# A fused block on eight cores: who issues two kinds of DMA, which engine normalises, when the fills go, in which banks the last chunks work, and in what order

## What was changed

SyncE's `save` and `max_rows` DMAs are issued by ScalarE. The middle chunks' normalisation moves from ScalarE to GpSimd, in the first stage (chunks 2 to 4) and in the last (0 to 2). The fills become four pairs of DMAs in SyncE's planned list, the last two copied from tile 3. The weights' chain keeps its 13 steps, with the factor of the activations needed from step 6 instead of 4. Attention ends with tiles 4 and 7 instead of 7 and 4; the last chunks are cut anew, and the last two have banks of their own. Priorities change, and with them the order on every engine.

```diff
...
     ("b_normed", "ACT", 0.08, 0.4, None), ("b_zT", "PE", 0.1, 0.2, TAKE), ("b_zT_copy", "ACT", 0.17, 0.107, FREE),
     ("b_qk", "PE", 0.1, 0.6, TAKE), ("b_p1", "ACT", 0.17, 0.214, None), ("b_m1", "PE", 0.1, 0.15, None),
     ("b_p2", "ACT", 0.17, 0.214, None), ("b_m2", "PE", 0.1, 0.15, None), ("b_p3", "ACT", 0.17, 0.214, FREE),
-    ("save", "SP", 0.38, 0.0, None)]
+    ("save", "ACT", 0.42, 0.0, None)]
 VALUES = [("b_v", "PE", 0.0, 0.3, TAKE), ("b_v_copy", "ACT", 0.17, 0.107, FREE)]
 LAST = [("t_onT", "PE", 0.05, 0.2, TAKE), ("t_onT_copy", "ACT", 0.17, 0.107, FREE), ("t_proj", "PE", 0.05, 0.25, TAKE),
         ("t_x2", "DVE", 0.15, 0.135, FREE)] + [("t_" + s, *rest) for s, *rest in FFN] + [
...
 
 
 HOP, OWN_HOP = 0.13, 0.06
-DMA_LAG = dict(save=2.6, load=2.8, max_rows=2.3, store=2.0)
+DMA_LAG = dict(save=2.6, load=2.8, max_rows=2.3, store=2.0, fill=5.0)
 PE_LAG = 0.17
 OVERLAP = dict(DVE=0.06, ACT=0.08, Pool=0.03, PE=0.0, SP=0.0)
 TOP_UNITS, EXP_BANKS, GROUPS_KEPT, OUTPUTS_KEPT = 2, 2, 4, 2
...
 
 WEIGHTS_AT, WT_AT, TANH_AT, VALUES_AT = 4.3, 8.3, 4.3, 4.3
 X_AT = [3.3, 4.9, 7.5, 8.5, 9.5]
-URGENT = [60.0, 40.0, 20.0, 10.0, 0.0]
-URGENT_WEIGHTS = 45.0
-URGENT_LAST = [0.0, 0.0, 0.0, 0.0, 0.0]
-ENGINES_AT = dict(DVE=3.3, Pool=3.9, PE=3.6, ACT=3.9, SP=13.0)
+URGENT = [387.0, 248.3, 77.0, 36.1, -4.5]
+URGENT_WEIGHTS = 272.8
+URGENT_LAST = [-2.3, -111.3, 100.0, 196.6, -186.9]
+ENGINES_AT = dict(DVE=3.3, Pool=3.9, PE=3.6, ACT=3.9, SP=6.9)
 
 FIRST_CHUNKS = [(0, 1), (1, 1), (2, 2), (4, 2), (6, 2)]
 FIRST_BANKS = ["misc", "exp0", "exp1", "misc", "misc"]
-FIRST_ON_ACT, LAST_ON_ACT = (2, 3, 4), (0, 1, 2)
-ATTENTION = [0, 1, 2, 3, 5, 6, 7, 4]
-LAST_CHUNKS = [(0, 2), (2, 2), (5, 1), (6, 2), (4, 1)]
-SOONER = {}
+FIRST_NORMED_BY = ["DVE", "DVE", "Pool", "Pool", "Pool"]
+LAST_NORMED_BY = ["Pool", "Pool", "Pool", "DVE", "DVE"]
+ATTENTION = [0, 1, 2, 3, 5, 6, 4, 7]
+LAST_CHUNKS = [(0, 2), (2, 2), (5, 2), (7, 1), (4, 1)]
+LAST_BANKS = ["misc", "misc", "misc", "top0", "top1"]
+SOONER = {"products": 6.9, "top": -26.7, "o_norm": 34.1, "fill": -39.6, "maxT": 35.4, "load": 48.9,
+           "save": 31.7, "pv": 1.4, "b_v_copy": 8.4, "back": 58.6, "split": 56.2, "o_recip": 39.9, "scores": 27.8, "o_copy": -10.2}
+
+FILLS = [(1, 1), (2, 2), (4, 2), (6, 2)]
+FILLED_FROM = [0, 0, 3, 3]
 
 
 class Plan:
...
             after = [self.step(name, n, engine, fixed + each * size, after, bank, use, least)]
         return after
 
-    def normalised(self, steps, on_dve):
-
-        if not on_dve:
+    def normalised(self, steps, engine):
+
+        if engine == "ACT":
             return steps
-        return [(s, "DVE", 0.1, 0.23, None) if s.endswith("normed") else (s, *rest) for s, *rest in steps
+        fixed, each = dict(DVE=(0.1, 0.23), Pool=(0.1, 0.45))[engine]
+        return [(s, engine, fixed, each, None) if s.endswith("normed") else (s, *rest) for s, *rest in steps
                 if not s.endswith("nmr")]
 
     def in_turn(self, steps):
...
         for n in range(SPLIT_STEPS):
             last = [self.step("weight_split", n, "DVE", 0.28, last, "top1", FREE if n == 1 else None)]
         weights = last
-        self.also("weight", 4, ("act_factor", FACTOR_STEPS - 1))
+        self.also("weight", 6, ("act_factor", FACTOR_STEPS - 1))
         self.step("wT", 0, "PE", 0.85, [], "top0", TAKE, least=WT_AT)
         self.step("wT_copy", 0, "ACT", 0.6, [("wT", 0)], "top0", FREE)
         last = []
...
         for n in range(PARTS):
             last = [self.step("bias_row", n, "ACT", 0.22, last)]
         for c, (i0, n) in enumerate(self.first):
-            steps = self.normalised(FIRST, c not in FIRST_ON_ACT)
+            steps = self.normalised(FIRST, FIRST_NORMED_BY[c])
             self.chain(steps, c, n, FIRST_BANKS[c], [], X_AT[c])
             for name, *_ in steps:
                 self.nodes[name, c]["urgent"] = URGENT[c]
...
             zeros = self.step("values_zero", c, "ACT", 0.52 * n, [], least=VALUES_AT)
             ones = self.step("values_one", c, "Pool", 0.15, [zeros])
             self.chain(VALUES, c, n, FIRST_BANKS[c], [("b_p3", c), ones])
+        for g, (i0, n) in enumerate(FILLS):
+            self.step("fill", g, "SP", 1.8, [("load", (1, PARTS))] if FILLED_FROM[g] else [], least=6.9)
+        fill_of = {i: g for g, (i0, n) in enumerate(FILLS) for i in range(i0, i0 + n)}
         tops, exps, groups = [], [], []
         for order, i in enumerate(self.attention):
             t = i % self.per_batch
             heads, width = self.bank_heads(i), (t + 1) * P
             cols = heads * width
             for u in range(self.top_units(i)):
-                ready = [("load", (i, PARTS)), *weights, ("wT_copy", 0)] + tops[-TOP_UNITS:][:1] * (len(tops) >= TOP_UNITS)
+                ready = [("fill", fill_of[i])] if i else []
+                ready += [("load", (i, PARTS)), *weights, ("wT_copy", 0)] + tops[-TOP_UNITS:][:1] * (len(tops) >= TOP_UNITS)
                 made = self.step("products", (i, u), "PE", BANKS_EACH * (cols + heads * P) * 0.00043, ready)
                 tops.append(self.step("top", (i, u), "DVE", 0.15 + BANKS_EACH * cols / 960, [made]))
             last = [tops[-1]]
...
                 last = [self.step("split", (i, part), "Pool", 0.21, last)]
             last = [self.step("maxT", i, "PE", 0.08, last, "misc", TAKE)]
             last = [self.step("maxT_copy", i, "ACT", 0.27, last, "misc", FREE)]
-            last = [self.step("max_rows", i, "SP", 0.76, last)]
+            last = [self.step("max_rows", i, "ACT", 0.76, last)]
             per_group = self.units(i) // NG
             for g in range(NG):
                 for u in range(per_group * g, per_group * (g + 1)):
...
             last = [self.step("o_recip", i, "DVE", 0.25, last)]
             last = [self.step("o_norm", i, "DVE", 0.28, last, "misc", FREE)]
         for c, (i0, n) in enumerate(self.last):
-            steps = self.normalised(LAST, c not in LAST_ON_ACT)
-            self.chain(steps, c, n, "misc", [("o_norm", i) for i in range(i0, i0 + n)])
+            steps = self.normalised(LAST, LAST_NORMED_BY[c])
+            ready = [("o_norm", i) for i in range(i0, i0 + n)]
+            if LAST_BANKS[c] != "misc":
+                ready += tops[-TOP_UNITS:]
+            self.chain(steps, c, n, LAST_BANKS[c], ready)
             for name, *_ in steps:
                 self.nodes[name, c]["urgent"] = URGENT_LAST[c]
         for name, *_ in FIRST:
...
 
         def lag(node, follower):
             engine = nodes[node]["engine"]
-            if engine == "SP":
+            if node[0] in DMA_LAG:
                 return DMA_LAG[node[0]]
             if engine == "PE":
                 return PE_LAG + (0.0 if nodes[follower]["engine"] == "PE" else HOP)
...
         series = [sb(f"series{n}", [P, NB + 1]) for n in range(2)]
         factor = sb("factor", [P, NB + 1])
         inv_factor = sb("inv_factor", [P, NB + 1])
-        w_amax, w_floor, w_pow2, w_unit, w_inv, w_scale = [sb(f"w_{n}", [P, NB]) for n in ("amax", "floor", "pow2", "unit", "inv", "scale")]
+        w_amax, w_floor, w_pow2, w_inv, w_half, w_scale = [sb(f"w_{n}", [P, NB]) for n in ("amax", "floor", "pow2", "inv", "half", "scale")]
         w_tmp = [sb(f"w_tmp{n}", [P, D]) for n in range(4)]
         act_factor = factor[:, NB:NB + 1]
         act_inv_factor = inv_factor[:, NB:NB + 1]
...
         consts_set, deltas_loaded, ffn_w_loaded, weights_loaded, bias_loaded = [
             ctx.enter_context(nc.semaphore(n))
             for n in ("consts_set", "deltas_loaded", "ffn_w_loaded", "weights_loaded", "bias_loaded")]
-        tanh_done, fills_set, early_filled, late_filled = [
-            ctx.enter_context(nc.semaphore(n)) for n in ("tanh_done", "fills_set", "early_filled", "late_filled")]
+        tanh_done, fills_set = [ctx.enter_context(nc.semaphore(n)) for n in ("tanh_done", "fills_set")]
+        filled = [ctx.enter_context(nc.semaphore(f"filled{g}")) for g in range(len(FILLS))]
 
         x_loaded, saved = [[ctx.enter_context(nc.semaphore(f"{name}{c}")) for c in range(len(plan.first))]
                            for name in ("x_loaded", "saved")]
         loaded, max_rows = [[ctx.enter_context(nc.semaphore(f"{name}{i}")) for i in range(TILES)]
                             for name in ("loaded", "max_rows")]
+
+        fill_of = {i: g for g, (i0, n) in enumerate(FILLS) for i in range(i0, i0 + n)}
 
         def chunk(step, c):
             i0, n = (plan.last if step.startswith("t_") or step == "store" else plan.first)[c]
...
             for c, (i0, n) in enumerate(plan.first[2:], 2):
                 sp.dma_start(x_in[:, i0:i0 + n, :], x_tiles[:, i0:i0 + n, :]).then_inc(x_loaded[c], 16)
 
-            sp.wait_ge(fills_set, 2)
-            for tiles, filled in ((slice(1, 2), early_filled), (slice(2, TILES), late_filled)):
-                k = tiles.stop - tiles.start
-                for stack in (q_stack, k_stack):
```

(71 more changed lines are left out.)

## The program it belongs to

```python
def _L0_ffn_ref(x, weight, bias, delta_w, delta_act):   # FP4 in blocks of 32 for x and weight
    x_q = mxfp4_pseudo_quant(x, delta_act)
    w_q = mxfp4_pseudo_quant(weight, delta_w.reshape(-1, 1))
    return jnp.einsum('bsd,od->bso', x_q, w_q) + bias
# attention: 16 heads of 8, causal, T = 512, D = 128, x is (16, 512, 128), all f32
x = x + 0.5 * ffn(layernorm(x))
x = x + attn(layernorm(x)) @ Wo.T
x = x + 0.5 * ffn(layernorm(x))
```

## The kernel as it stood

| what | value |
|---|---|
| time, median of 3 runs | 154.23 us (153.21 to 154.41) |
| time of the profiled execution | 154.44 us |
| its span, slowest core (core 3) | 152.9 us |
| spans of the 8 cores | 149.2 to 152.9 us |
| busy TensorE matmul, VectorE, ScalarE, GpSimd | 107.9, 99.6, 78.7, 45.8 us |
| share of the chain that ended last: TensorE, issue, VectorE, DMA, ScalarE, SyncE's queue | 51%, 12%, 9%, 8%, 7%, 7% |

### Profiler output for the unedited kernel

The page is one execution under the profiler, slowest core; times in us unless marked ns, Lnnn a source line. Parts: engine busy times, 40 slices in busy tenths (PEclk is TensorE's granted clock), DMA queues, the critical chain, the costliest instruction groups (busy, mean ns, idle before and its releaser), DMA issues.

```text
span 152.9 us, 4396 instructions; the slowest of 8 cores (149.2 to 152.9 us)
## 1 busy us (share of the span) xinstructions
PE 107.9 (71%) x1379; PEld 75.7 (50%) x1379; DVE 99.6 (65%) x269; ACT 78.7 (51%) x173; POOL 45.8 (30%) x119
## 2 busy tenths in 40 slices
PE   0021378488855937999999999999798787955232
PEld 0010246255544625665877777777576565733021
DVE  4799996800991852489985967896835770226870
ACT  3773327444315525538555767676778968620010
POOL 7662222400207201511313132353434212602200
PEclk9999999758999997799999999999999999995555
DMA  2588888645464663226400000000000000110001
GB/s 39 144 195 173 171 173 169 129 134 174 107 193 117 174 155 94 76 43 185 119 2 10 3 0 8 4 0 4 5 8 2 4 2 4 34 39 0 17 0 51
DMA packets 12278, 11.33 MB, mean 74 GB/s; under 512 B 7504, under 2 KB 10320, under 8 KB 12256
## 3 DMA queue, kind: packets, MB, share of 16 engines
q1 hardware_dynamic: 11968, 11.05, 29.3%
q10 hardware_dynamic: 288, 0.00, 0.1%
HBM read 5.64 MB, written 2.10 MB: 51 GB/s over the span
## 4 chain that ended last, share of the span: by engine, by line
PE 51%; issue 12%; DVE 9%; DMA 8%; ACT 7%; SPq 7%; POOL 2%; POOLq 1%; ACTq 0%; DVEq 0%
PE exp L835 16%; PE pv L835 12%; PE top L835 12%; PE misc L835 6%; SPq L471 4%; DMA q_stack<-max_T 3%; ACT probs L634 3%; PE misc L975 3%; DMA qk_scratch<-qk_parts 3%; DMA delta<-L_ffn_delta_w 2%; SPq L466 2%; ACT qk_parts L565 1%; PE misc L983 1%; POOL b_rstd L528 1%; ACT zT L565 1%
## 5 line engine op out<-in xcount | busy, mean ns | idle before, releaser
L812 DVE TENSOR_REDUCE neg_max<-top 128x2 f32<-128x768 f32 (+3 forms) x44 | 47.6, 1122 | 21.4 <-PE top L835 21.2
L634 ACT ACTIVATE probs<-exp 128x512 f32<-128x512 f32 (+1 forms) x88 | 45.2, 557 | 23.1 <-PE exp L835 22.6
L835 PE MATMUL exp<-q_stack,k_stack 128*128 128x128 bf16 x320 | 29.3, 223 | 9.5 <-DMA q_stack<-max_T 6.3
L543 POOL TENSOR_SCALAR_AFFINE_SELECT probs<-probs 128x512 f32<-128x512 f32 x32 | 20.1, 636 | 48.7 <-ACT probs L634 48.6
L835 PEld LDWEIGHTS exp<-q_stack,k_stack 128*128 128x128 bf16 x320 | 19.7, 98 | 19.0 <-issue 16.8
L835 PE MATMUL top<-k_stack,q_stack 128*128 128x512 bf16 (+3 forms) x128 | 27.4, 302 | 1.0 <-DMA k_stack<-qk_scratch 0.7
L835 PE MATMUL pv<-probs,values 128*32 128x128 f32 x640 | 23.1, 278 | 1.1 <-POOL probs L543 0.7
L835 PE MATMUL top<-causal,ident_bf 128*128 128x128 bf16 (+2 forms) x88 | 21.6, 246 | 0.0
L835 PEld LDWEIGHTS pv<-probs,values 128*32 128x32 f32 x640 | 16.2, 111 | 4.8 <-issue 3.1
L835 PEld LDWEIGHTS top<-k_stack,q_stack 128*128 128x128 bf16 x128 | 11.4, 98 | 8.2 <-issue 3.2
L835 PEld LDWEIGHTS top<-causal,ident_bf 128*128 128x128 bf16 x88 | 8.7, 98 | 0.4
(11 more groups left out here) (125 smaller groups left out, 159.6 us busy)
## 6 DMA issues: line engine op xcount, KB each, us to landing
q_stack<-qk_scratch SPq DMA_DIRECT2D x8, 288.0 KB
k_stack<-qk_scratch SPq DMA_DIRECT2D x24, 96.0 KB
q_stack<-q_stack SPq DMA_DIRECT2D x1, 1344.0 KB
k_stack<-k_stack SPq DMA_DIRECT2D x1, 1344.0 KB
qk_scratch<-qk_parts SPq DMA_DIRECT2D x3, 384.0 KB, 3.9
x_in<-L_attn_x SPq DMA_DIRECT2D x3, 128.0 KB, 2.9
qk_scratch<-qk_parts SPq DMA_DIRECT2D x2, 192.0 KB, 4.6
out<-x_in SPq DMA_DIRECT2D x3, 128.0 KB, 1.8
```

The lines of the kernel that those rows point to most:

```text
L543: G.affine_select(out=own, in_=own, compare_op=ALU.is_ge, fill=0.0, base=0, pattern=[[0, HG], [1, P]], channel_multiplier=-1).then_inc(don ...
L634: nc.scalar.activation(probs[:, group % GROUPS_KEPT, start:start + width], EXP[scores.index(n) % len(EXP)][:, 0:width], ACT.Exp, scale=SCALE)\
L812: V.tensor_reduce(neg_max[:, i, heads[0]:heads[0] + BANKS_EACH * len(heads)], by_bank[:, :, 0:len(heads) * width].rearrange("p b (h k) -> ...
L835: return nc.tensor.matmul(out, lhsT, rhs, start=start, stop=True, skip_group_check=True)
```

## Forecast, written ahead of the run

First feed-forward stage bounds until about 37 us, then SyncE's queue, TensorE to 115 us, TensorE and ScalarE by turns, lastly a serial chain. Gains 4 + 4 + 1 - 2 = 7 us: 147.2 us, between 141.5 and 153.

## On the chip

Slower: a run takes 6.2% more time than it did.

The changed kernel took 163.94 us (median of 4 runs, 162.22 to 164.40) against 154.30 us for the kernel before on the same chip. The ratio is 1.062, 95% interval 1.053 to 1.072. The profiled execution took 164.37 us, and its slowest core (core 2) has a span of 162.8 us.

The account below looks back on a forecast made before the run.

Parts of the forecast that it names:

- maxima leave by ScalarE, past the load issues: In attention, maxima sent by ScalarE pass load issues between 43.5 and 52.7 us; 4 of TensorE's 6.3 us waits return.
- The strongest case against a gain: Loads and fills set attention's start, nothing back; eight issues stall exponentials 6.4 us: 156.6 us; over 1% slower had 0.07.
- ScalarE's issues, 2 us lost: Eight maxima issues on ScalarE, near 0.89 us each, lie on the path where TensorE and ScalarE alternate: 2 us lost.
- The tail, 4 us back: In the last 13 us, own banks and tile 4 ahead of 7 give 3.5, VectorE steps 1.5, less 1: 4 us.
- The start, 1 us back: Weights' chain, saves that don't queue behind loads, and later fills together give 1 us.

## Afterwards

### Why the prediction was wrong

**What was predicted.** 147.2 us, 4.6% faster: 4 us from row maxima that leave by ScalarE's queue, 4 us in the tail, 1 us at the start, less 2 us for ScalarE's issues. Measured: 163.94 against 154.30 us, ratio 1.062 (1.053 to 1.072).

**The step that failed: "maxima leave by ScalarE, past the load issues ... I expect 4 of the 6.3 us back".** It took TensorE's wait for the maxima as the price of SyncE's queue, and took the DMAs' own time as given. The wait grew from 6.3 to 9.9 us, because the fills, whose move stood in the sum as a small gain, within 1 us, are the main cause of the measured outcome. The change takes 1.8 MB of copies out of 16 to 28 us, where the DMA engines now move only 18 GB/s and no other work waits for them, and puts them at 40 and 59 us, where loads and maxima decide when attention starts. With the late fills alone added to the kernel before, it took 164.61 us against 154.10 us beside it (ratio 1.066, 1.053 to 1.079), and TensorE waited 9.9 to 11.4 us for maxima on every core, where it waited 2.1 to 6.3 us before. On the middle core (the median of the eight spans, averaged over the runs) the late fills cost 7.9 us, and the whole change 8.3 us. With the fills alone put early again in the changed kernel, the one run that can be compared took 156.13 us against 155.35 us for before, and the wait was 2.8 to 4.3 us on every core.

**The trace of before had less than 4 us to give.** The forecast read the stretch from the first maxima's issue at 43.51 us to the second's at 52.74 us as time behind load issues. But ScalarE had the maxima ready to send only at 42.4 and 50.9 us, when these copies ended (timeline of before):
```profile
42.16 0.27 ACT L565 ACTIVATE max_T<-misc 48x128 bf16<-48x128 bf16 x1 [0.97 <-PE misc L937]
50.66 0.27 ACT L565 ACTIVATE max_T<-misc 48x128 bf16<-48x128 bf16 x1
```
So they stood in SyncE's queue for 1.1 and 1.8 us, 2.9 us in all. The second maxima's wait ended with a DMA of 5.34 us, not with an issue, which hinted at the DMA engines' load. After, this DMA took 8.81 us. The slowest core was a poor sample too: the other seven waited 2.1 to 3.6 us for maxima in all, not 6.3 us.

**The strongest case against a gain,** as the forecast put it, named loads and fills as what sets the start of attention, but gave that a price of zero (no gain) and put the loss on ScalarE's issues. The runs showed the reverse.

**ScalarE's issues, 2 us lost: over-sized.** From the copy of tile 1's attention output to that of the last tile it is 66.2 us before and 66.3 us after on the slowest cores, with eight issues of 0.73 to 1.36 us in ScalarE's queue. With saves and maxima issued by SyncE again the kernel took 163.66 us, ratio 1.055 (1.050 to 1.060), which overlaps the change's interval.

**The tail, 4 us back: near on the slowest cores.** From the last tile's output copy to the last addition it is 16.0 us before and 12.5 us after, 3.5 us; by medians over the cores it is 2.5 us. How much each part of the tail's change gives (banks, order of tiles) was not taken apart. Ahead of it GpSimd costs some: a pair of tiles is normalised on GpSimd in 1.78 us, and TensorE waited 1.69 us for that chunk with the last tile's values ready behind it in its list. With VectorE normalising, the stretch from tile 1 to the last tile took 63.7 us, not 66.3, on the slowest cores, and 63.9, not 65.1, by medians. The whole kernel took 162.88 us even so, ratio 1.049 (1.043 to 1.055).

**The start, 1 us back: no gain shown.** On the slowest cores the first save goes out at 28.2 us, not at 24.7 us. VectorE's list now has the statistics of tiles 2 and 3 ahead of the activations' factor. Its timeline in the changed kernel shows that it waited there for an input (in brackets):
```profile
11.00 0.48 DVE L755 BATCH_NORM_STATS2 stats<-x_in 128x6 f32<-128x128 f32 x2 [1.78 <-DMA x_in<-L_attn_x]
11.55 0.17 DVE L732 TENSOR_SCALAR factor<-series 128x5 f32<-128x5 f32 x1
```
That wait differs by core, and four of the eight cores have none there. Over the cores the first chunk's quantised values start at a median of 13.4 us, against 12.3 us. With the fills early and VectorE's list the same, the median is 12.4 us, and in the kernel before with the late fills added, which has the old list, it is 13.2 us. So the 1 us can't be put down to the order: with the same list the median moves as much from one execution to another.

**What stays open.** With the fills early the changed kernel still brings no gain: on its middle core it is 1.5 us behind before. In that run 5.9 us are lost ahead of tile 1's output copy, and the later stages give about 4 us back. The traces point at the order of TensorE's list, but don't show it as the cause. Between tile 0's first scores and the transposition of tile 1's maxima it now has ten of tile 2's products instead of four, and takes a median of 6.3 us over the cores, where it took 4.0 us. The transposition of tile 0's maxima is 3.0 us later too, and its scores begin at 51.8 us, not at 48.0 us. No run changed that order alone: the one with the old priorities (ratio 1.097) also moved all four late fills to 43 to 49 us. The first maxima's DMA still took 5.81 us on ScalarE's queue with the fills early (from 48.41 us), while SyncE's were 3.6 us from issue at 43.51 to use at 47.14 us before. With VectorE normalising as well the kernel took 158.01 us (ratio 1.027), though its middle core is only 1.4 us behind: its slowest core lies 4.1 us above the middle one on average, that of the kernel before 1.4 us. Why the cores lie further apart was not studied.

### What to carry to other kernels

Look for when the DMA engines are idle, not only at the queue in which an issue stands: a large copy that waits for nothing and isn't needed soon belongs in the idle stretch, even if it comes long before its use. A list made from fixed DMA lags (here 5.0 us for a fill, 2.8 us for a load, 2.3 us for maxima) doesn't know that transfers share the engines, so check its order against the measured landings. Give small transfers that the critical path waits for a clear stretch; here another issuing engine alone didn't give it to them. Before a wait is priced as queueing, subtract when its data was ready, and look at more cores than the slowest.

### What the runs showed of the hardware

- **TensorE came back slow from the long waits.** In the changed kernel the granted clock was full at 45 to 50 us, then 0.57 at 50 to 55 us, where TensorE was busy 1.42 of 5 us, and it was 0.54 again at 70 to 75 us, right after the wait of 5.54 us. The same 128x384 matmul took 0.52 us at 55.15 us and 0.33 us from 57.64 us on. So these waits cost more than their own length. From 60 to 75 us seven cores of the kernel before, whose second wait was at most 1.7 us, had the full clock throughout, and the eighth, which waited 3.39 us, had 0.72 at 60 to 65 us; in the changed kernel all eight fell, to 0.54 to 0.76 at 70 to 75 us. The Trainium skill, page "TensorE: Matmul & The Clock Gate", Part 1, says that throttled is the default state and that activity releases it (1.2 and 2.4 GHz). The rows after waits agree; in the first 16 us the granted clock stands at full although TensorE was busy 1.80 us, so there they don't show it.
```profile
54.77 0.48 PE L865 MATMUL top<-k_stack,q_stack 128*128 128x384 bf16 x1 [0.61 <-DMA k_stack<-qk_scratch]
...
55.15 0.52 PE L865 MATMUL top<-k_stack,q_stack 128*128 128x384 bf16 x1
...
57.64 0.33 PE L865 MATMUL top<-k_stack,q_stack 128*128 128x384 bf16 x1
```
- **The same first DMAs land at different times on different cores.** The attention weights, issued in the same place in every kernel, let TensorE start at 7.6 to 9.6 us over the eight cores before, at 7.7 to 10.6 us after, and at 8.2 to 13.3 us with the late fills alone. A comparison of slowest cores carries this, which is why medians over the cores stand beside it above.
- **GpSimd normalised one 128x128 tile in 0.83 to 0.87 us** on average, where the list counted 0.45 us. ScalarE took 0.49 us on average before, two overlapping ones 0.88 us, and VectorE 0.34 us.
